# A two-stage graph network on one core: edge sums within tiles of 128 edges, mended across tiles once a layer

## What was changed

The gather stage no longer carries sums across tiles. `hLM`, `hT`, `hTV`, `hLK`, `hLS`, `hIN` and all that fills and uses them are gone; one product per tile stays. After the last round of each layer the sums are mended: sync loads the last row of each tile's totals (`cL`, 392 rows in four blocks), TensorE multiplies it with a fixed mask `CM` that says which earlier tiles end with the key that a tile begins with (ten products), ScalarE copies the result (`cC`), and GpSimd adds each block's rows to `tot_d` with four indirect scatters that add, at the row of the last edge of the tile's first run (`CEI`). Only then does `totals_in` begin. `CM` and `CEI` are made in `derive`, with new loads of the tiles' last keys (`LKC`) and first keys (`FT`) and a second turn with TensorE.

```diff
-                        sp.dma_start(LKC[0:U, :], skey_d[0:R * U * P].rearrange("(i u p) -> u i p", u=U, p=P)
+                        sp.dma_start(LKC[:, 0:NB - 1], skey_d[0:(NB - 1) * P * P].rearrange("(b q p) -> q b p", q=P, p=P)
...
-                        sp.dma_start(FK[:, :], skey_d[0:R * U * P].rearrange("(o i n) -> o i n", o=1, n=U * P)[:, :, 0]
+                        sp.dma_start(FT[:, :], skey_d[0:R * U * P].rearrange("(o t p) -> o t p", o=1, p=P)[:, :, 0]
...
                 totals_out(m, R - 1, 0)
+                for s in range(2):
+                    sp.wait_ge(h_st[s], 16 * (m + 1) * RS[s])
+                for b, n in BLOCKS:
+                    sp.dma_start(cL[0:n, b, 0:AW[m]],
+                                 tot_d[m][b * (P // U) * P:(b * (P // U) + n // U) * P, :]
+                                 .rearrange("(i p) (u w) -> i u p w", p=P, u=U)[:, :, P - 1, :]).then_inc(c_ld, 16)
                 if m == 0:
                     g_store(R - 1)
...
-            pool.memset(STEP[:, :, :], 1.0)
+            pool.memset(UT[:, :], 1.0)
...
                 for s in range(2):
                     pool.wait_ge(h_st[s], 16 * (m + 1) * RS[s])
+                for b, n in BLOCKS:
+                    pool.wait_ge(c_ev, NB * m + b + 1)
+                    pool.indirect_dma_start(tot_rows[m], bass.IndirectOffsetOnAxis(ap=CEI[0:n, b:b + 1], axis=0),
+                                            cC[0:n, b, 0:AW[m]], None, bounds_check=edge_last, oob_is_err=False,
+                                            compute_op=ALU.add).then_inc(c_sc, 16)
                 if m == 0:
                     pool.wait_ge(g_st, 16 * NT)
+                pool.wait_ge(c_sc, 16 * NB * (m + 1))
                 totals_in(0, 0, 0)
...
-                    act.wait_ge(h_lp, r + 1)
-                    act.copy(hLS[:, s, 0:AW[m]], ps[6 + s][0:U + 1, 0:AW[m]]).then_inc(h_ls, 1)
...
+                for b, n in BLOCKS:
+                    act.wait_ge(c_mm, NB * m + b + 1)
+                    act.copy(cC[0:n, b, 0:AW[m]], ps[b][0:n, 0:AW[m]]).then_inc(c_ev, 1)
...
-                    for u in range(U):
-                        mm = pe.matmul(last, hLM[:, s, u, :], hX[:, s, u, 0:w], start=(u == 0),
-                                       stop=(u == U - 1 and first_round))
...
-                        mm = pe.matmul(last, hT[:, :], hLS[:, 1 - s, 0:w], start=False, stop=True)
...
-                            mm = pe.matmul(total(u, j, b), hIN[s][0:U + 1, u, :], hLS[:, s, 0:w], start=False, stop=True)
+                            mm = pe.matmul(total(u, j, b), hA[:, s, u, :], hX[:, s, u, 0:w], start=True, stop=True)
                         mm.then_inc(h_sb, 1)
 
                 b_rounds(pe, h_round)
+                pe.wait_ge(c_ld, 16 * NB * (m + 1))
+                pe.wait_ge(h_ev, R * (m + 1))
+                for b, n in BLOCKS:
+                    for a, k in BLOCKS[0:b + 1]:
+                        mm = pe.matmul(ps[b][0:n, 0:AW[m]], CM[0:k, a, b * P:b * P + n], cL[0:k, a, 0:AW[m]],
+                                       start=(a == 0), stop=(a == b))
+                    mm.then_inc(c_mm, 1)
...
+                    pe.matmul(ps[2][:, 0:ET], ones_row[:, :], FT[:, :], start=True, stop=True).then_inc(s_turned, 1)
+                    pe.wait_ge(s_turn, 2 * (PACK - 7) + 5)
+                    for b, n in BLOCKS:
+                        pe.matmul(ps[4][0:n, b:b + 1], SC[:, 3, b * P:b * P + n], EIGHT[:, :], start=True, stop=False)
+                        mm = pe.matmul(ps[4][0:n, b:b + 1], BASE[:, b * P:b * P + n], ones_row[:, 0:1], start=False, stop=True)
...
+                for b, n in BLOCKS:
+                    link(v.tensor_scalar(CM[:, b, :], ps[2][:, 0:ET], LKC[:, b:b + 1], None, ALU.is_equal))
+                    v.tensor_tensor(CM[:, b, b * P:b * P + n], CM[:, b, b * P:b * P + n], UT[:, 0:n], ALU.mult)
+                link(v.tensor_tensor(SC[:, 3, :], ps[2][:, 0:ET], keys[:, 0, :], ALU.is_equal))
+                turn()
+                for b, n in BLOCKS:
+                    ins = v.tensor_copy(CEI[0:n, b:b + 1], ps[4][0:n, b:b + 1])
...
-                    v.tensor_copy(hLK[:, s:s + 1], LKC[0:U + 1, bass.ds(i, 1)]).then_inc(h_own, 1)
...
-                    v.scalar_tensor_tensor(out=hIN[s][0:U + 1, :, :], in0=hKB[0:U + 1, s, :, :],
-                                           scalar=hLK[:, s:s + 1], in1=STEP[0:U + 1, :, :], op0=ALU.is_equal,
-                                           op1=ALU.mult).then_inc(h_m, 1)
+                    v.tensor_tensor(hA[:, s, :, :], hKB[:, s, :, :], own.unsqueeze(2).to_broadcast([P, U, P]),
+                                    ALU.is_equal).then_inc(h_m, 1)
```

More of the change, by code:

```diff
@@ L90, in gnn_program @@
     tot_d = [own_d[0], own_d[1], own_d[1]]
+    tot_rows = [t.rearrange("q (u w) -> (q u) w", u=U) for t in tot_d]
     rec_d = dram("rec_d", (R * P, U * RW))
@@ L159, in gnn_program @@
         NEED = sb("NEED", [1, NT // 2], I32)
-        STEP = sb("STEP", [P, U, P])
-        LKC = sb("LKC", [P, R])
+        BLOCKS = [(b, min(P, ET - b * P)) for b in range(-(-ET // P))]
+        NB = len(BLOCKS)
+        LKC = sb("LKC", [P, NB])
+        CM = sb("CM", [P, NB, ET])
+        UT = sb("UT", [P, P])
+        CEI = sb("CEI", [P, NB], I32)
+        EIGHT = sb("EIGHT", [P, 1])
+        BASE = IDX[0:1, 6, 0:ET].bitcast(F32)
         SGB = sb("SGB", [P, 7], I32)
@@ L361, in gnn_program @@
             "p (s u c) -> p s u c", s=2, u=U)
-        hIN = [aS[:, :, :].rearrange("p k (u e) -> p (k u) e", e=P), aH[:, :, :, :].rearrange("p k j c -> p (k j) c")]
+        cL = aS[:, :, :].rearrange("p k n -> p (k n)")[:, 0:NB * (C + EA)].rearrange("p (b c) -> p b c", b=NB)
+        cC = aH[:, :, :, :].rearrange("p k j c -> p (k j c)")[:, 0:NB * (C + EA)].rearrange("p (b c) -> p b c", b=NB)
+        c_ld, c_mm, c_ev, c_sc = [sem(n) for n in ["c_ld", "c_mm", "c_ev", "c_sc"]]
         dO = sb("dO", [P, U * (C + EA)])
         hO = [dO[:, :], aO[:, :, :, :, :].rearrange("p k m j c -> p (k m j c)")[:, 0:U * (C + EA)]]
[L365 to L369, removed]
         hRB = sb("hRB", [P, 2, U, RW])
@@ L372, in gnn_program @@
         h_kb, h_rb, h_g, h_st = sems("h_kb", 2), sems("h_rb", 2), sems("h_g", 2), sems("h_st", 2)
[L373 to L374 removed]
+        h_gi, h_m, h_sb, h_ev = [sem(n) for n in ["h_gi", "h_m", "h_sb", "h_ev"]]
         h_groups = [[(0, 1, 2), (3, 4, 5), (6, 7)], [(0, 1, 2, 3), (4, 5, 6, 7)], [(0, 1, 2, 3), (4, 5, 6, 7)]]
@@ L821, in _ @@
             pool.memset(RT[:, :, :, COL_ONE:COL_ONE + 1], 1.0)
-            pool.affine_select(out=STEP[0:U, :, :], in_=STEP[0:U, :, :], compare_op=ALU.is_gt, fill=0.0, base=0,
-                               pattern=[[1, U], [0, P]], channel_multiplier=-1)
+            pool.iota(BASE.rearrange("o (i u) -> o i u", u=U), pattern=[[P * U, R], [1, U]], base=-U, channel_multiplier=0,
+                      allow_small_or_imprecise_dtypes=True)
+            pool.affine_select(out=UT[:, :], in_=UT[:, :], compare_op=ALU.is_gt, fill=0.0, base=0,
+                               pattern=[[1, P]], channel_multiplier=-1)
             pool.memset(self_ea[:, :, 0:1], 1.0)
@@ L1468, in h_round @@
                     pe.wait_ge(h_m, r + 1)
-                    last = ps[6 + s][0:U + 1, 0:w]
-                    first_round = isinstance(i, int) and i == 0
-                    for u in range(U):
-                        mm = pe.matmul(last, hLM[:, s, u, :], hX[:, s, u, 0:w], start=(u == 0),
-                                       stop=(u == U - 1 and first_round))
[L1474 to L1477, removed]
-                        mm = pe.matmul(last, hT[:, :], hLS[:, 1 - s, 0:w], start=False, stop=True)
-                    mm.then_inc(h_lp, 1)
                     if m or past(i - 2):
```

35 lines of the change are left out of this document (10 added, 25 removed).

## The computation

```python
def _gin_layer(x, ei, ea, p, concat):
    ee = ea @ enc_w + enc_b
    src = x[ei[1]]
    h = jnp.concatenate([src, ee], axis=1) if concat else src + ee
    agg = jax.ops.segment_sum(h, ei[0], num_segments=x.shape[0])
    h = agg @ w1 + b1
    h = jax.nn.relu(_bn_eval(h, g, be, rm, rv))
    return h @ w2 + b2
```

## Where the time went without the edit

| what | value |
|---|---|
| median of three runs | 10302.37 us |
| profiled execution: time | 10326.38 us |
| profiled execution: span from first to last instruction | 10324.8 us |
| mean granted TensorE clock | 0.787 of full |
| PE busy | 7322.6 us (71%) |
| POOL busy | 6281.8 us (61%) |
| DVE busy | 5093.3 us (49%) |
| ACT busy | 4338.3 us (42%) |
| DMA, mean over the span | 189 GB/s |

### Its profile

How to read it: one execution, slowest core, us unless ns; L and a number is a source line. 1 busy time by engine, 2 the same in 40 slices (tenths; PEclk the granted TensorE clock), 3 DMA queues, 4 the chain that set the end, 5 groups by cost and what they waited for, 6 DMA issues and landing times.

```text
span 10324.8 us, 167066 instructions
## 1 busy us (share of the span) xinstructions
PE 7322.6 (71%) x38956; PEld 5218.6 (51%) x38956; DVE 5093.3 (49%) x21932; ACT 4338.3 (42%) x8882; POOL 6281.8 (61%) x6361
## 2 busy tenths in 40 slices
PE   5666666688006830377455569999998999997999
PEld 3333333377006730277233346776665776665667
DVE  5666666699448851499333334443222332222344
ACT  5666666544003410288333345663114554112444
POOL 5666666477775777566777767503666732666740
PEclk8777777799558965699566679997668998668999
DMA  4555555476564555566455568754337874336997
GB/s 146 170 178 175 174 174 173 146 201 190 194 211 156 176 169 199 178 207 204 146 169 175 171 211 269 245 180 133 116 116 232 277 234 158 119 115 228 307 303 243
DMA packets 1504521, 1952.60 MB, mean 189 GB/s; under 512 B 225291, under 2 KB 956601, under 8 KB 1497979
## 3 DMA queue, kind: packets, MB, share of 16 engines
q1 hardware_dynamic: 1277908, 1482.13, 44.0%
q0 software_dynamic: 196784, 388.68, 13.4%
q10 hardware_dynamic: 29558, 79.29, 2.2%
HBM read 1042.90 MB, written 939.92 MB: 192 GB/s over the span
## 4 chain that ended last, share of the span: by engine, by line
PE 27%; POOL 15%; issue 10%; DMA 6%; DVE 3%; ACT 3%; SPq 1%; POOLq 0%; DVEq 0%; ACTq 0%
PE ps L1520 8%; PE ps L1533 8%; POOL aT L997 7%; POOL hRB L982 4%; POOL bXs L917 3%; DMA eET<-eaT_d 2%; PE ps L1492 2%; PE ps L1521 2%; PE ps L1472 2%; PE ps L1491 2%; PE ps L1510 2%; DMA aT<-x_d,hGI 1%; POOL agg_d L1029 1%; ACT bSW L1118 1%; DMA aYG<-tot_d 1%
## 5 line engine op out<-in xcount | busy, mean ns | idle before, releaser
L997 POOL DMA_INDIRECT aT<-x_d,hGI x784 | 846.2, 1079 | 1248.2 <-DMA x_d<-aH 775.9
L1029 POOL DMA_INDIRECT agg_d<-aYG,fOI x1176 | 1203.3, 1023 | 460.1 <-issue 331.8
L1520 PE MATMUL ps<-aS,W1X 128*128 128x512 f32 x2352 | 1221.9, 600 | 52.6 <-DMA eET<-eaT_d 51.8
L1221 ACT ACTIVATE aT<-ps,BNT,BNS 128x512 f32<-128x512 f32 x1176 | 903.7, 774 | 662.2 <-PE ps L1521 640.3
L1533 PE MATMUL ps<-W,aT 128*128 128x128 f32 x9408 | 1108.4, 276 | 38.7 <-ACT aS L1215 38.7
L1280 PE MATMUL ps<-aT,W 128*128 128x512 f32 x1176 | 839.6, 821 | 384.8 <-DVE aT L1699 384.5
L1533 PEld LDWEIGHTS ps<-W,aT 128*128 128x128 f32 x9408 | 1073.5, 192 | 62.9 <-ACT aS L1215 59.8
L1472 PE MATMUL ps<-aT,hLM 128*9 128x128 f32 (+1 forms) x2352 | 531.9, 417 | 658.4 <-DMA aT<-gc_d,hGI 535.2
L917 POOL DMA_INDIRECT bXs<-x_d,bGI x784 | 790.6, 1008 | 250.8 <-issue 225.1
L1472 PEld LDWEIGHTS ps<-aT,hLM 128*9 128x9 f32 x2352 | 297.0, 131 | 866.9 <-issue 569.0
L1699 DVE TENSOR_TENSOR aT<-aT,aS 128x512 f32<-128x512 f32 x588 | 395.1, 687 | 529.1 <-ACT aS L1084 528.9
(11 more groups left out here) (359 smaller groups left out, 17323.5 us busy)
## 6 DMA issues: line engine op xcount, KB each, us to landing
x_d<-aO SPq DMA_DIRECT2D x392, 256.0 KB
x_d<-aH SPq DMA_DIRECT2D x392, 256.0 KB
msg_d<-bXs SPq DMA_DIRECT2D x147, 512.0 KB, 2.7
bXs<-msg_d SPq DMA_DIRECT2D x147, 512.0 KB
bXd<-skey_d ACTq DMA_DIRECT2D x147, 512.0 KB, 3.8
aX<-y_d SPq DMA_DIRECT2D x292, 256.0 KB
agg_d<-zeros SPq DMA_DIRECT2D x197, 290.0 KB, 4.2
agg_d<-zeros SPq DMA_DIRECT2D x197, 256.0 KB, 3.6
```

What stands on the lines that cost most here:

```text
L997: pool.indirect_dma_start(hX[:, s, u, 0:C], None, gin_in[m], bass.IndirectOffsetOnAxis(ap=hGI[:, s, u:u + 1], axis=0), bounds_check=n_last ...
L1029: pool.indirect_dma_start(agg_d[m], bass.IndirectOffsetOnAxis(ap=fOI[:, s, u:u + 1], axis=0), fS[:, s, u * AW[m]:(u + 1) * AW[m]], None, b ...
L1221: act.activation(eZ[:, k, h, :], ps[2 + 2 * k + h][:, :], ACT.Relu, bias=BNT[:, m, h:h + 1], scale=BNS[:, m, h:h + 1]).then_inc(e_zr, 1)
L1520: pe.matmul(z, W1X[:, m, h * P:(h + 1) * P], eHT[:, k, :], start=True, stop=False)
```

## Forecast, written ahead of the run

A two-buffer loop of products, issue and landing bounds layers 1 and 2, GpSimd's issue afterwards. From 10302.4 us, 260.7 + 13.6 - 29 + 3 - 2 = 246.3 comes off: 10056 us, range 9995 to 10150.

## Timing with the edit

The kernel now needs 2.2% less time.

The changed kernel takes 10075.87 us (median of 4 runs, 10072.83 to 10084.73), the kernel before 10303.29 beside it: ratio 0.9781, 95% interval 0.9764 to 0.9798, 227 us less. The profiled execution took 10072.83 us with a span of 10071.2. The forecast was 10056 in 9995 to 10150.

A forecast was written before the change was run, and what follows sets the result against it.

The forecast's parts named there:

- rounds, layers 1 and 2: Gather rounds of layers 1 and 2: bound by GpSimd's issue at 10.80 us a round after the change, gaining 260.7 us.
- tail and mending, layers 1 and 2: End of layers 1 and 2: 13.6 us gained behind the last gather, 29 us paid for mending sums.
- layer 0: Gather stage of layer 0: a gain of 3 us, from a loss of 15 to a gain of 25.
- derive: Before the last GAT layer's gathers: some 9 us of added vector-engine work, 7 hidden, 2 paid (0 to 8).
- Rival 4: Rounds of layers 1 and 2 don't get shorter, as something hidden holds the buffer: 10317 us; chance 0.03.
- rival 3: End of each layer: the adding scatter works row by row, costing 2446 us, about 12500 in all; chance 0.03.
- issue of a round: GpSimd in layers 1 and 2: eight gathers a round at 1.30 us from start to start, 10.40 us.
- The mask's term: Layers 1 and 2: writing mask hA on the vector engine lengthens GpSimd's gathers by 0.4 us a round.
- Rival 1: Layers 1 and 2: the mask blocks a gather in full each round, 11.63 us a round, 10137 in all; chance 0.14.
- Products: TensorE in rounds of layers 1 and 2: eight 128x128 products at 0.72 us each, 5.8 us instead of 12.5.
- Rival 2: End of each layer: a dear mending with adding scatters one after another, 31 us a layer, 10106 in all; chance 0.10.
- The 5 us from hIN: Layer 0's rounds: without the vector engine's hIN write, GpSimd loses 0.1 us a round less, 5 us.

## Looking back

### Why the prediction came out as it did

| step | forecast, us | measured, us | from |
|---|---|---|---|
| rounds, layers 1 and 2 | -260.7 | -241.5 | 661.0 to 540.2, 657.5 to 536.8 |
| tail and mending, layers 1 and 2 | +15.4 | +12.6 | last gather to totals 20.1 to 25.3, 20.1 to 27.5 |
| layer 0 | -3 | -1.1 | first gather to totals 1099.8 to 1098.7 |
| derive | +2 | +8.0 | first to last message gather 518.2 to 526.2 |
| sum | -246.3 | -222.0 | |

The medians differ by 227.4. The profiled executions differ by 253.6, since other stages, which the change doesn't touch, were 31.6 us shorter in this one.

**The mechanism of the rounds was right.** The loop of products, issue and landing set the rounds; without it GpSimd's issue does. Carry-backs taken out alone, a gather taken out and products doubled all say so. Rival 4 (rounds don't get shorter) and rival 3 (rows one by one) are refuted.

**The mis-sized term is the issue of a round.** I put it at 8 x 1.30 = 10.40, though the one loop that was already bound so took 10.58 a round; that row I quoted and didn't use. The 0.18 (8.8 us in 49 rounds) are three stops of 2.0 to 2.2 us, 5.4 beyond the ordinary gap, a pitch of 1.305 instead of 1.30, and a few longer gathers, and the trace of before shows the first of them:

```profile
3898.19 1.00 POOL L917 DMA_INDIRECT bXs<-x_d,bGI  x1 [0.31 <-issue]
3901.23 1.02 POOL L917 DMA_INDIRECT bXs<-x_d,bGI  x1 [2.04 <-issue]
```

In the changed kernel's layer 1, by adding up its rows: 392 gathers 1.305 apart make 511.6 us, 41 long gathers add 20.6 and three stops 7.0, together 539.2 of 540.2. The mask's term, 20.6/49 = 0.42 a round, comes out at the 0.40 that I chose, but by luck: I took the middle of 0.67 and layer 0's 0.11, and that 0.11 was misread. It counts line 997 alone, while half of layer 0's gathers are line 982's. In the trace of before these were busy for

```profile
4926.00:6011.00 1085.00, 413.77 (x392) 0.61 0.55 168
```

instead of 392 x 0.997 = 390.8, another 0.47 a round. The mask cost gathers 0.58 a round in layer 0, not 0.11. With 10.58 + 0.40 the forecast would have been 17.6 us higher (98 x 0.18), at 10074.

**Rival 1** took the mask's whole 1.22 us as the price. What was missing is the phase: a gather already under way when the mask starts isn't longer, and the next one ends 0.88 us after the mask (0.87 to 0.89 for all 41 long ones of layer 1), so only the part of the mask beyond that gather's start is paid. The Trainium skill (SBUF — State Buffer, Who interferes with whom) has an exclusive lock on a port pair that the vector engine and GpSimd share, and gives ScalarE ports of its own. The trace agrees where the mask starts first, with 41 long gathers beside the vector engine's masks and none beside ScalarE's. Where the gather starts first it shows no blocking: in layer 1 the mask takes 1.22 to 1.23 us whenever it starts.

**Products** were sized wrongly without effect: 5.8 us at the lower clock, measured 3.4 to 3.8 at a granted clock of 0.57. I took the 0.72 of a single product for each of eight in a row, while the x16 row beside it, eight narrower products in a row, already said 0.45.

**The mending** came out near in sum and wrong in its path. Behind the store's landing I had 1.3 + 2.65 + 6.1 + 0.6 + 3.0 = 13.7; measured are 3.77 to the first product, 1.95 to the first scatter, 7.04 for four scatters and 1.90 of landing, 14.66. I had TensorE as the long part and three scatters beneath it; it is the other way round. Rival 2's one-after-another scatters are real, at 1.9 us and not 4.3 each, since their landings overlap. The two errors nearly cancel. The tail lost 8.8 us, not 6.8 (11.3 without mending against 20.1).

**Layer 0** came near by errors that cancel. Last gather to totals was 38.9 us before, is 30.9 without the mending and 37.8 with it: so the gain that I put at 3 is 8.0, and the excess of the mending that I put at 4.8 is 6.9. The 5 us from hIN did not come, though gathers did get shorter: all 784 together were 25.9 us over 1.0 before and are 5.7 now. The mask moved and now holds GpSimd's own index copy at the head of a round instead, before and after:

```profile
L976 POOL COPY rGI<-IDX x49: 188/199/206, 4925.0 to 5978.2; 128x8 int32 x44, 128x8 int32<-128x8 int32 x5
L988 POOL COPY rGI<-IDX x49: 190/649/1227, 4912.9 to 5965.4; 128x8 int32 x44, 128x8 int32<-128x8 int32 x5
```

That is 9.7 us in all before and 29.6 now, what the gathers gave back; each of the 28 copies over 0.3 us between the first and the last gather of rows ends 0.04 to 0.05 us after a mask. First to last gather stays at 1062.

**derive** missed by 6 us in this execution and by 3.5 in the second (523.7 - 518.2 = 5.5). 3.6 are the stride of eight that the change gives to FK, in a line that the excerpt above leaves out (`FK = FT.rearrange("o (i u) -> o i u", u=U)[:, :, 0]`): 2.35 us a comparison instead of the 1.42 that it took before, and beside it gathers of 2.0 to 2.2 us. I had priced only what was added, and that rightly: from the end of the last pass ahead of derive to the first comparison it was 3.5 us before and is 13.1 now, 9.6 more where I had 9. The 2.5 us by which the first execution is longer than the second go with the vector engine's start, 2.1 us later beside the gathers; the kernel is the same.

### What to carry to other kernels

When a loop becomes bound by another engine, take the pace from a loop that the trace shows already bound by it, whole, and not from the pitch of its instructions: stops that come every hundred instructions aren't in a pitch. Price operations that keep their line but get a new operand shape, as well as those added. Where one engine holds up another, count all of the other's instructions and not one line of them. A correction done once a layer is cheap in work and dear in latency: ask which of its steps are one behind the other on one queue, and how much of it ends later anyway, as in layer 0, where half of the mending was hidden.

### What the runs showed of the hardware

- A vector engine mask (1.22 us, both inputs in SBUF) holds up the GpSimd instruction that starts during it: a lengthened indirect gather ends 0.87 to 0.89 us after the mask (layer 1), a lengthened small copy 0.04 to 0.05 us after it (layer 0). The same mask on ScalarE lengthens no gather of layers 1 and 2.
- GpSimd's indirect gathers stop behind the 113th, 225th and 337th, for 2.0 us in the message gathers, 2.4 to 2.9 in layers 1 and 2 of the changed kernel (two executions) and 3.9 to 5.3 in the three runs without the vector engine's mask there. Single stops of 3.8 to 4.9 are also seen with the mask (products doubled, plain scatters, mending drawn apart, seven gathers). With seven a round they come behind the same gathers. What the stop is stays open; no run changed a gather's size.
- Adding makes an indirect scatter's issue 1.56 us instead of 0.98 and its landing 3.3 instead of 2.3 (medians of twelve).
- On one partition, a 1225-element comparison with a stride of eight elements in one input took 2.35 us instead of 1.42.
- The granted clock of layer 1's gather stage doesn't simply follow TensorE's busy time: 0.61 before with 621 us, 0.57 after with 187, 0.73 with the products doubled (263), and 0.78 in the kernel before without its carry-back products (288). I had forecast a fall towards 0.5.
